# Two chains of four heads instead of four chains of two in the output projection of an attention kernel

## What was changed

In the groups 0 to 6, a chain of the output projection now runs over all four heads of the group: per half n of the columns one bank, four steps with three rescalings between them, one reading into Y. The last group keeps chains of two heads, now of the heads 0, 1 and 2, 3 by `first_head` and `last_head`, in the order 0, 2, 1, 3. The table of ratios of the output's scales grows from two to three of each four heads. The numbers in WHEN, WEIGHTS, SLACK and AHEAD, by which `plan()` chooses the order of all engines, are new ones throughout; the work outside of the output projection is the same.

```diff
-LAST_CHAINS = ((0, 0, 0), (1, 0, 0), (0, 1, 0), (0, 0, 1), (1, 0, 1), (1, 1, 0), (0, 1, 1), (1, 1, 1))
...
-WHEN = {"turn_x": (-2.973, -2.314), "lora": (8.217, 8.729), "base": (8.149, 8.849), "first_k": (-1.558, -1.311),
-        "k": (-1.355, -1.289), "first_q": (-1.311, -0.047), "q": (-0.948, -0.778), "scores0": (-0.591, 0.284),
-        "scores1": (-0.171, 0.224), "turn0": (0.347, 0.441), "turn1": (0.435, 0.983), "values0": (-0.931, -0.187),
-        "values1": (0.802, 1.478), "output": (1.565, 1.833), "late_output": (0.749, 0.878), "last_output": (0.609, 0.976),
...
+WHEN = {"turn_x": (-2.964, -2.187), "lora": (8.304, 8.94), "base": (8.23, 8.897), "first_k": (-2.096, -1.747), "k": (-1.355, -1.289),
+        "first_q": (-1.045, -0.114), "q": (-0.851, -0.681), "scores0": (-0.606, 0.269), "scores1": (-0.342, 0.214),
+        "turn0": (0.348, 0.453), "turn1": (0.435, 0.962), "values0": (-0.746, -0.117), "values1": (0.803, 1.478),
+        "output": (1.565, 1.833), "late_output": (0.739, 1.268), "last_output": (0.559, 0.833), "first_v": (-1.431, -0.285),
...
-WEIGHTS = {"k": -2.036, "q": -2.038, "o": 1.273, "v": -1.621, "ar": 6.502, "b": 6.406, "first_k": -6.198, "first_v": -0.687,
...
+WEIGHTS = {"k": -2.071, "q": -2.038, "o": 1.216, "v": -1.747, "ar": 6.465, "b": 6.665, "first_k": -6.198, "first_v": -0.968,
+           "base": 6.678, "bases": -0.381}
+
+
+def first_head(u, h):
+
+    return 0 if u + 1 < NKV else h // 2 * 2
+
+
+def last_head(u, h):
+
+    return REP - 1 if u + 1 < NKV else h // 2 * 2 + 1
+
+
+def output_steps(u):
+
+    if u + 1 < NKV:
+        return [("output", u, n, h) for h in range(REP) for n in range(2)]
+    return [("output", u, n, h) for hs in ((0, 2), (1, 3)) for h in hs for n in range(2)]
...
-        chains = [(p, n, e) for p in range(2) for e in range(2) for n in range(2)] if u + 1 < NKV else LAST_CHAINS
-        put("O", [("output", u, *x) for x in chains], *when("output"))
+        put("O", output_steps(u), *when("output"))
...
-AHEAD, SPARE = 72.96, 0
+AHEAD, SPARE = 83.91, 0
...
 def chain(step):
 
-    return step[:4] if step[0] in ("project", "output") else step[:2] if step[0] == "base" else step
+    if step[0] == "output":
+        return *step[:3], first_head(step[1], step[3])
+    return step[:4] if step[0] == "project" else step[:2] if step[0] == "base" else step
...
-            u, p, n, e = at
-            return [("weight", u, f"o{2 * p + e}"), ("context_low", u, 1)] + ([("rescale", "output", u, p, n, 0)] if e else [])
+            u, n, h = at
+            return [("weight", u, f"o{h}"), ("context_low", u, 1)] + ([("rescale", "output", u, n, h - 1)] if h > first_head(u, h) else [])
...
-            return [("output", *at, 1)]
+            u, n, h = at
+            return [("output", u, n, last_head(u, h))]
...
-            if kind == "project" and op[4] + 1 < KT or kind == "output" and not op[4]:
+            if kind == "project" and op[4] + 1 < KT or kind == "output" and op[3] < last_head(op[1], op[3]):
                 queues["ACT"]["rescale"].append(("rescale", *op))
-            if kind == "output" and op[4]:
-                queues["DVE"]["read"].append(("add", *op[1:4]))
+            if kind == "output" and op[3] == last_head(op[1], op[3]):
+                queues["DVE"]["read"].append(("add", *chain(op)[1:]))
...
-        ratios = sb("ratios", [P, 3 * HEADS + 6 * NKV + KT * HEADS // 2])
+        ratios = sb("ratios", [P, 3 * HEADS + 6 * NKV + KT * NKV * (REP - 1)])
...
-                nc.gpsimd.tensor_tensor(out=ratio_o.rearrange("p t h -> p (t h)"), in0=scales_o[:, :, 0], in1=pairs_o[:, :, 1],
+                nc.gpsimd.tensor_tensor(out=ratio_o, in0=scales_o[:, :, 0:REP - 1], in1=chunks_o[:, :, 1:REP],
...
-                    by = ratio_q[:, e, h:h + 1] if kind == "project" else ratio_o[:, 2 * at + n, u * REP // 2 + w:u * REP // 2 + w + 1]
+                    by = ratio_q[:, e, h:h + 1] if kind == "project" else ratio_o[:, (2 * w + n) * NKV + u, e:e + 1]
...
-            def add(u, p, n):
-                step = ("output", u, p, n, 1)
+            def add(u, n, first):
+                h = last_head(u, first)
+                step = ("output", u, n, h)
 
                 if seen.new(outputs_full, output_at[step]):
                     dve.wait_ge(outputs_full, output_at[step])
 
-                if before_of["add", u, p, n]:
-                    if seen.new(read_done, before_of["add", u, p, n]):
-                        dve.wait_ge(read_done, before_of["add", u, p, n])
-                h = u * REP + 2 * p + 1
+                if before_of["add", u, n, first]:
+                    if seen.new(read_done, before_of["add", u, n, first]):
+                        dve.wait_ge(read_done, before_of["add", u, n, first])
+                h += u * REP
                 for e in range(2):
                     t = 2 * n + e
-                    if not before_of["add", u, p, n]:
+                    if not before_of["add", u, n, first]:
...
-            def output(u, p, n, e):
-                step, h = ("output", u, p, n, e), 2 * p + e
+            def output(u, n, h):
+                step, first = ("output", u, n, h), h == first_head(u, h)
 
                 if seen.new(weight_done, weight_at[u, f"o{h}"]):
                     pe.wait_ge(weight_done, weight_at[u, f"o{h}"])
                 if seen.new(ctx_done, half_at[u, 1]):
                     pe.wait_ge(ctx_done, half_at[u, 1])
-                if e == 0:
+                if first:
                     take_ring(step)
                 else:
-                    need = rescaled_at["output", u, p, n, 0]
+                    need = rescaled_at["output", u, n, h - 1]
                     if seen.new(rescaled, need):
                         pe.wait_ge(rescaled, need)
                 high, low = (ap[:, u % 2::2 - u % 2, :].rearrange("p c (t h q) -> p c t h q", t=4, h=REP)[:, :, :, h, :] for ap in (ctx_high, ctx_low))
                 for m in range(2):
                     cols = slice((2 * n + m) * P, (2 * n + m + 1) * P)
-                    mm = exact(place(step)[:, two(m)], W[:, weight_slot(f"o{h}"), cols], high, low, e == 0 and m == 0)
+                    mm = exact(place(step)[:, two(m)], W[:, weight_slot(f"o{h}"), cols], high, low, first and m == 0)
                 mm.then_inc(outputs_full, 1)
```

More of the change, by code:

```diff
@@ L51, in late_rows @@
     return range(4, NT)
-WHEN = {"turn_x": (-2.973, -2.314), "lora": (8.217, 8.729), "base": (8.149, 8.849), "first_k": (-1.558, -1.311),
-        "k": (-1.355, -1.289), "first_q": (-1.311, -0.047), "q": (-0.948, -0.778), "scores0": (-0.591, 0.284),
-        "scores1": (-0.171, 0.224), "turn0": (0.347, 0.441), "turn1": (0.435, 0.983), "values0": (-0.931, -0.187),
-        "values1": (0.802, 1.478), "output": (1.565, 1.833), "late_output": (0.749, 0.878), "last_output": (0.609, 0.976),
[L60 to L65, removed]
+WHEN = {"turn_x": (-2.964, -2.187), "lora": (8.304, 8.94), "base": (8.23, 8.897), "first_k": (-2.096, -1.747), "k": (-1.355, -1.289),
+        "first_q": (-1.045, -0.114), "q": (-0.851, -0.681), "scores0": (-0.606, 0.269), "scores1": (-0.342, 0.214),
+        "turn0": (0.348, 0.453), "turn1": (0.435, 0.962), "values0": (-0.746, -0.117), "values1": (0.803, 1.478),
+        "output": (1.565, 1.833), "late_output": (0.739, 1.268), "last_output": (0.559, 0.833), "first_v": (-1.431, -0.285),
[3 rows of a table added]
+        "last_k": (-1.533, -0.883), "last_q": (-1.039, -0.886), "last_v": (-0.697, 0.416), "last_scores0": (-0.077, -0.076),
+        "last_scores1": (-0.6, 0.641), "last_turn0": (0.163, 0.429), "last_turn1": (0.985, 1.964), "last_values0": (-0.595, -0.207),
+        "last_values1": (-0.789, 0.562), "last_turn_v": (-0.152, 0.896)}
@@ L66 @@
 WHEN.update({f"{a}_{b}": WHEN[b] for a in ("first", "last") for b in ("k", "q", "v", "scores0", "scores1", "turn0", "turn1", "values0", "values1", "turn_v")
              if f"{a}_{b}" not in WHEN})
-WEIGHTS = {"k": -2.036, "q": -2.038, "o": 1.273, "v": -1.621, "ar": 6.502, "b": 6.406, "first_k": -6.198, "first_v": -0.687,
-           "base": 7.003, "bases": -0.359}
+WEIGHTS = {"k": -2.071, "q": -2.038, "o": 1.216, "v": -1.747, "ar": 6.465, "b": 6.665, "first_k": -6.198, "first_v": -0.968,
+           "base": 6.678, "bases": -0.381}
@@ L150 @@
 TURNED = ("turn", "turn_v", "turn_x", "turn_hidden")
-AHEAD, SPARE = 72.96, 0
[L153 to L157, removed]
+AHEAD, SPARE = 83.91, 0
+SLACK = {"square": -0.0, "moved": 75.71, "moved_low": 22.55, "ratios": 24.33, "stats": 64.22, "scale": 77.77, "normalise": 92.47,
+         "gather": -35.86, "logits": -5.66, "routing": -8.17, "lora_read": 17.78, "high": 33.4, "low": 115.51, "max": 6.27,
+         "exp": -12.43, "inverse": -9.57, "norm": -19.83, "rescale": -1.85, "terms": -27.72, "sum": -16.26, "split": 8.71,
+         "read": -17.03, "vt": -133.22, "turn_v": 1.52, "context": -58.1, "context_low": 7.84, "weight": -53.62, "first_weight": -4.26,
+         "late_ratios": 21.89, "linear_weight": 10.1}
```

(41 more changed lines are left out.)

## The computation

```python
def _dequant_matmul(x, qw, scales):
    w = (qw.astype(jnp.float32) - ZERO) * jnp.repeat(scales, GS, axis=0)   # GS = 128
    return x @ w
...
    q = _apply_rope(q, cos, sin)
    k = _apply_rope(k, cos, sin)
    k = jnp.repeat(k, rep, axis=1)                                         # rep = 4
    v = jnp.repeat(v, rep, axis=1)
    scores = jnp.einsum('bhqd,bhkd->bhqk', q, k) / math.sqrt(HD)           # HD = 128
    scores = jnp.where(causal[None, None], scores, jnp.finfo(scores.dtype).min)
    attn = jax.nn.softmax(scores.astype(jnp.float32), axis=-1).astype(q.dtype)
    ctx = jnp.einsum('bhqk,bhkd->bhqd', attn, v)
    ctx = ctx.transpose(0, 2, 1, 3).reshape(b, s, NH * HD)                 # 32 heads x 128
    return _dequant_matmul(ctx, qw_o, scales_o)                            # 4096 -> 512
...
x = x + _L0_attn_ref(xn, ...) + _L0_ffn_ref(xn, ...)                       # 2 x 1024 x 512
```

## Where the time went without the edit

| what | us |
|---|---|
| median of 3 runs | 320.79 |
| lowest and highest run | 319.85, 324.93 |
| the profiled execution: its time | 320.47 |
| the profiled execution: span of its slowest core | 318.7 |
| spans of all 8 cores | 312.8 to 318.7 |
| busy: TensorE matmul | 299.3 (94%) |
| busy: VectorE, ScalarE, GpSimd | 251.2 (79%), 246.4 (77%), 234.2 (73%) |

### One profiled run, no edit

The page is one execution under the profiler, slowest core; times in us unless marked ns, Lnnn a source line. Parts: engine busy times, 40 slices in busy tenths (PEclk is TensorE's granted clock), DMA queues, the critical chain, the costliest instruction groups (busy, mean ns, idle before and its releaser), DMA issues.

```text
span 318.7 us, 5633 instructions; the slowest of 8 cores (312.8 to 318.7 us)
## 1 busy us (share of the span) xinstructions
PE 299.3 (94%) x1772; PEld 247.0 (78%) x1772; DVE 251.2 (79%) x572; ACT 246.4 (77%) x552; POOL 234.2 (73%) x277
## 2 busy tenths in 40 slices
PE   7799998999999999999997999999989989998794
PEld 3357765677788998898877988998879869897694
DVE  1881667799977979879993999888948998798735
ACT  1267988959789897989896789987997899767230
POOL 1484799883899699849769978799757799777700
PEclk9999999999999999999999999999999999999799
DMA  6937231344627416563477237515582248446401
GB/s 163 295 132 194 81 99 35 113 126 92 196 53 201 111 40 165 123 142 105 95 175 187 91 104 187 160 59 137 113 185 97 51 103 231 131 113 163 141 2 66
DMA packets 49646, 40.28 MB, mean 126 GB/s; under 512 B 4816, under 2 KB 39248, under 8 KB 49616
## 3 DMA queue, kind: packets, MB, share of 16 engines
q1 hardware_dynamic: 49472, 39.75, 47.5%
q10 hardware_dynamic: 144, 0.17, 0.4%
HBM read 26.79 MB, written 0.52 MB: 86 GB/s over the span
## 4 chain that ended last, share of the span: by engine, by line
PE 57%; POOL 15%; ACT 6%; issue 6%; SPq 5%; DVE 5%; DMA 5%; POOLq 0%; DVEq 0%; ACTq 0%
PE ring L1495 14%; PE ring L1490 13%; PE ring L1496 13%; PE O_ps L1490 12%; SPq L834 4%; POOL W L927 4%; PE ring L1652 3%; DMA probs<-in_x 3%; ACT ring L1151 2%; POOL rope_a L959 2%; DMA landed<-in_qw_q 2%; POOL ctx_low L990 2%; DVE probs L1373 1%; PE ring L1622 1%; POOL K_low L975 1%
## 5 line engine op out<-in xcount | busy, mean ns | idle before, releaser
L1495 PE MATMUL ring<-xnT_high,W 128*128 128x256 f32 (+1 forms) x256 | 87.8, 359 | 4.6 <-ACT ring L1151 1.4
L1496 PE MATMUL ring<-xnT_low,W 128*128 128x256 f32 (+1 forms) x256 | 82.5, 338 | 0.0
L1156 ACT ACTIVATE ring<-ring,ratios 128x256 f32<-128x256 f32 x160 | 63.7, 463 | 9.0 <-PE ring L1496 8.3
L1151 ACT ACTIVATE ring<-ring,ratios 128x512 f32<-128x512 f32 x96 | 60.9, 672 | 11.9 <-PE ring L1496 11.8
L927 POOL TENSOR_SCALAR W<-landed 128x512 fp32r<-128x512 int32 x80 | 49.5, 619 | 28.1 <-DMA landed<-in_qw_o 9.8
L1495 PEld LDWEIGHTS ring<-xnT_high,W 128*128 128x128 f32 x256 | 48.1, 188 | 18.8 <-ACT ring L1151 6.1
L1496 PEld LDWEIGHTS ring<-xnT_low,W 128*128 128x128 f32 x256 | 48.3, 189 | 2.8
L959 POOL TENSOR_TENSOR rope_a<-rope_a,rope_b 128x512 f32<-128x512 f32 x32 | 41.2, 1289 | 8.2 <-DVE rope_b L1354 4.5
L982 POOL TENSOR_TENSOR moved_low<-moved,moved_high 128x512 fp32r<-128x512 f32 x32 | 40.9, 1290 | 4.5 <-ACT moved_high L1042 3.7
L1373 DVE CUSTOM_DVE_ANT_0 probs<-ring,mask_row 128x640 f32<-128x640 f32 (+3 forms) x32 | 32.3, 1012 | 7.0 <-PE ring L1490 6.6
L1107 ACT ACTIVATE probs<-probs,negmax 128x640 f32<-128x640 f32 (+3 forms) x32 | 32.0, 1002 | 6.8 <-DVE negmax L1373 6.5
(11 more groups left out here) (141 smaller groups left out, 711.9 us busy)
## 6 DMA issues: line engine op xcount, KB each, us to landing
landed<-in_qw_q SPq DMA_DIRECT2D x32, 256.0 KB, 3.8
moved<-probs SPq DMA_DIRECT2D x128, 64.0 KB, 2.2
landed<-in_qw_o SPq DMA_DIRECT2D x32, 256.0 KB, 3.7
R_sb<-rinv_rows SPq DMA_DIRECT2D x64, 64.0 KB, 2.1
probs<-in_x SPq DMA_DIRECT2D x4, 512.0 KB, 8.8
landed<-in_qw_k SPq DMA_DIRECT2D x8, 256.0 KB, 3.8
landed<-in_qw_v SPq DMA_DIRECT2D x8, 256.0 KB, 3.3
landed<-in_w_base_t SPq DMA_DIRECT2D x4, 256.0 KB, 3.8
```

Source lines behind the costliest of these rows:

```text
L1151: nc.scalar.activation(bank, bank, ACT.Copy, scale=by).then_inc(rescaled, 1)
L1156: done = nc.scalar.activation(bank[:, two(n)], bank[:, two(n)], ACT.Copy, scale=by)
L1495: nc.tensor.matmul(dst, weights, high, start=first, stop=True, skip_group_check=True)
L1496: return nc.tensor.matmul(dst, weights, low, start=False, stop=True, skip_group_check=True)
```

## Measured

The kernel now needs 0.63% more time.

The changed kernel took 321.72 us (median of 20 runs, 319.95 to 343.21) beside 320.5 us for the kernel before (20 runs, 317.52 to 324.93). The ratio is 1.0063 with a 95% interval of 1.0035 to 1.009: about 2 us slower. The forecast was 319.0 us. Runs that a lower clock on a whole die had disturbed are left out of the ratio; the highest times of the changed kernel are such runs.

A forecast was written before the change was run, and what follows sets the result against it. It took TensorE to bound the kernel between 40 and 285 us. From 320.8 us it took 2.5 for the new order and added 1 for a fuller ScalarE, 319.3 us; it predicted 319.0 us, between 315.0 and 324.0.

The forecast's parts named there:

- TensorE is the bound and its work stays: Between 40 and 285 us: TensorE bounds the kernel, no matmul is taken away, and only its standing time can be won.
- the exchange of 13.4 us of additions for 12.9 us of rescalings lies off the path: Seven groups: 28 additions leave VectorE, 28 rescalings join ScalarE; neither on the path if other matmuls stay between chain steps.
- the term of 1 to 4 us less by the new order: Last 34 us and scattered waits: the new order takes some 1 to 4 us off, entered in the sum as 2.5 us.
- The strongest way to the other side: Seven groups: a fuller ScalarE leaves each added gap open for two evictions, 0.92 us; 6.5 us in all, 327 us.
- the 1 us that the sum set aside for a fuller ScalarE: ScalarE's added rescalings fit its 2.99 us idle in the fullest stretch, leaving about 1 us; perhaps 1 us of cost.

## Afterwards

### Why the prediction was wrong

**The main cause.** The new order fetches the integer weights of the heads 1 to 3 of group 0's output projection late: the first of these transfers is issued at 99.6 to 101.5 us, by core, and was at 82.9 to 85.0 us in the kernel before. GpSimd stands until the first has landed. Behind these weights in its queue is one instruction on which TensorE's first output step waits, the low part of group 0's context. TensorE waits for it 1.57 us on the mean of the cores, up to 2.81 us; on two cores its clock fell to the lower level behind the wait, which cost another 0.36 us on the mean; and nothing makes that good later. With this instruction alone moved ahead of the weights of the heads 2 and 3, the gap was 0.28 us on the mean, the stretch from the first transposition of x to the first matmul of the low-rank part shrank from 268.2 to 266.7 us (265.7 us before the change), and the ratio to the kernel before was 0.9985 (0.995 to 1.002), where the changed kernel had 1.0063 in its own set of runs. In two kernels on one chip that both had six idle matmuls put into a wait of the last group, to hold TensorE's clock there, the same move took the mean span of the cores from 316.3 to 315.2 us; that is as low as the kernel before, if with a last stretch that those matmuls had shortened. That the late transfers make the low part late is read from the traces; they were not moved.

**Right: TensorE is the bound and its work stays.** The prediction said that between 40 and 285 us only its waits could change. The bare work up to the low-rank part, which is the usual time from each matmul's start to the next one's start, added up, is the same. So is the time lost beyond it between 70 and 220 us of this work: 16.3 us before, 16.0 us after.

**Right for most of this order, too simple as a rule: the exchange of 13.4 us of additions for 12.9 us of rescalings lies off the path.** In the changed kernel it does up to the last group: ScalarE's busy time rose by 8.8 us and VectorE's fell by 13.1 us on the slowest cores, and the time lost in the steady stretch did not move. But the room was made by the order. The longer chains in the order of the old numbers took 329.1 us in one run, with 6.7 us more lost up to 220 us of bare work than in the kernel before; the new order with the chains cut in two again took 330.42 us, 2.8% over the kernel before. The prediction treated chain and order as two separate terms; they are fitted to each other.

**Wrong: the term of 1 to 4 us less by the new order.** This is the step that failed. The prediction put a gain of 2.5 us into the last 34 us and the scattered waits, without a row that showed which waits would go; its sum of 319.3 us was then put at 319.0 us, with no reason given. The last stretch came out 0.5 us shorter in one trace and 0.1 us longer in another. The stretch before 115 us, which the prediction passed over, lost 3.3 us by 70 us of bare work. GpSimd, whose queue held TensorE up for most of this, stands in no term of the sum: of TensorE's waits the prediction weighed 1.4 and 0.7 us for ScalarE and 0.7 us for VectorE, while the longest entry of the same view was for GpSimd:

```profile
PE ring L1495 <- POOL W L927: 2.2, 2, 1.6
```

About 2 us of the 3.3 us is the wait named above, with the clock behind it. The other 1.2 us or so is lost by 60 us of bare work; three waits of TensorE between 71 and 79 us, which the new order has, fit it (core 3 of the changed kernel):

```profile
71.88 0.66 PE L1642 MATMUL ring<-ident,V_turned 128*128 128x128 f32 x4 [1.13 <-DVE negmax L1392]
75.41 0.45 PE L1510 MATMUL ring<-K_high,Q_high 128*128 128x384 f32 x1 [0.84 <-DVE rope_b L1366]
78.33 0.39 PE L1515 MATMUL ring<-xnT_high,W 128*128 128x256 f32 x1 [0.69 <-ACT early L1125]
```

The kernel before has other waits there, so these are the new order's share only in balance; they were not tried by themselves, and this part stays read from the traces.

**The strongest way to the other side was, in the main, not what happened.** It had a fuller ScalarE leave 0.92 us open in each of seven groups, 327 us in all. The time ended on that side, but at 321.72 us, for the most part by a wait in group 0. Its mechanism does show on a small scale: between 112 and 284 us TensorE's waits for rescalings of the output chains went from nothing to 0.6 and 0.4 us on the mean of the cores in two traces, while all its waits there came to 2.0 us before and to 1.8 and 2.1 us after. It shows plainly in group 6, whose new rescaling between the heads 1 and 2 keeps TensorE waiting for 1.3 to 2.7 us on all eight cores; the last stretch came out even all the same, as other waits of the kernel before are gone there. So the 1 us that the sum set aside for a fuller ScalarE cannot be told apart from the order.

**What stays open.** The size of the loss: two measurements of the changed kernel gave ratios of 1.0063 (1.0035 to 1.009) and 1.0024 (0.999 to 1.0057), and the second does not exclude that there is none; on that chip the mean span of the cores was 316.6 us against 315.2 us. Open too is what makes the other 1.2 us at the start.

The Trainium skill says on its page "Trainium Architecture — The Big Picture", section "Inside one NeuronCore", that each engine has an instruction stream of its own and that the engines meet only in semaphores. The trace agrees: GpSimd stood for 2.92 us until a transfer had landed, and the instruction that TensorE needed, three conversions behind, began at 107.18 us, though its input lay ready from 104.10 us on.

### What to carry to other kernels

When an order is chosen anew, its gain is no term to add to a forecast unless a row shows the wait that it takes away; look instead for the places where it can lose, above all where an instruction that TensorE needs stands in another engine's queue behind one that waits for a transfer. Sum up the time lost per stretch over all cores, against the bare time of the same matmuls: it showed here that the steady groups lost the same in both kernels and that one place in the first group lost most of the time. Then follow the late instruction back through the queues: here from TensorE's wait to GpSimd, and from there to the place of three transfers in SyncE's queue. Moving work from one full engine to another is worth what the order around it makes of it; judge the two together.

### What the runs showed of the hardware

The lower clock cost most of its share where TensorE went on with its matmuls. Behind the wait before the first output step the clock stood at the lower of its two levels (1.2 instead of 2.4 GHz) for 3.4 us on two cores of the changed kernel's first trace and on three of its second; 30 matmuls from that step on took 6.5 to 6.6 us on these five and 5.2 us on the eleven others, 1.4 us less.

In the last group less came back. The changed kernel's mean granted clock was 0.994 on the chip where it was run again, and four cores of its first trace showed the lower level behind waits of TensorE of 1.9 to 2.7 us in the last group. Six idle matmuls in that wait raised the mean clock to 0.998, but the mean span fell from 316.6 to 316.3 us only.

The Trainium skill, page "TensorE: Matmul & The Clock Gate", section "Terms", puts the penalty at about the time spent throttled times the share of pulses held back. By that rule 3.4 us at half the pulses would cost 1.7 us, an estimate; the traces show 1.4 us. The rise of the clock in the last group would be worth 0.004 x 316.6 = 1.3 us, also an estimate; the runs show 0.3 us, and the measurement decides. In the last group TensorE also waits for other engines, with these matmuls for 1.0 and 1.1 us for integer weights on two cores.
